# An adaLN block (attention and FP4 feed-forward) on eight cores: new instruction lists for every engine, finer waits, idle transposes

## The chip, the cores and the metric

The kernel runs on the 8 cores of one Trainium2 chip. Each core works on its own 4 of the 32 batches and on all weights; the cores exchange nothing. The metric is the device time of the slowest core in microseconds. Engines in the profile are PE (TensorE; PEld is its weight loads), DVE (VectorE), ACT (ScalarE), POOL (GpSimd) and SP (SyncE, which only issues DMAs here); a q behind a name is an engine's queue of issued DMAs.

## The reference

```python
mod = (silu(c) @ wmod).reshape(32, 6, 1, -1)        # sa, ca, ga, sb, cb, gb
ga = sign(ga) * max(abs(ga), 0.25)                  # gb the same
h = layernorm(x) * (1 + ca) + sa                    # x: 32 x 256 x 128
q, k, v = ((h @ W + b).reshape(b, 16, 8, 256) for W, b in ...)
attn = softmax(einsum('bhdt,bhds->bhts', k, v) * temperature)
x = x + ga * einsum('bhdt,bhts->bhds', q, attn)
h = layernorm(x) * (1 + cb) + sb
x = x + gb * fp4_linear(silu(fp4_linear(h, w_gate)) * fp4_linear(h, w_up), w_down)   # 128 -> 352 -> 128
```

The reshape cuts each 256 x 128 projection into 16 heads of 8 rows by 256 columns. `fp4_linear` quantises both operands in blocks of 16 along the last axis: the block's largest magnitude over 6 is the scale, the quotient is rounded to the FP4 grid and multiplied back.

## The kernel before

A core holds 4 batches (b = 0 to 3) of 256 rows, as two halves (a = 0, 1) of 128 partitions. Everything is in SBUF at once; the program is five lists of calls, one per engine, written out by hand. There is no scheduler: what stands in an engine's list runs in that order, and every handover between engines is a semaphore.

**Attention.** `stats1_rows`, `variance1` (with the mean), `rstd1_pow` and `normalise1` give xn; PE transposes it (`x_transpose`), `h_out` scales and shifts it, and `kv_proj` and `q_proj` project. `k_hi`, `v_hi`, `k_lo`, `v_lo` on DVE split k and v in two parts each. Batch 0 gets its stacked operands from PE by selection matrices (`first_stacks`, `stack_out`); batches 1 to 3 by a way through DRAM: four `store_split`, then one `load_v_stack` and four `load_k_stack`, whose destinations hold zeros elsewhere (`zero_k`, eight memsets of 128 x 1024, and `zero_q`, two, L516 to L525). For each head j = 0 to 15 there are `scores` on PE (two matmuls into one of four PSUM banks), `max_one` on DVE (L880), `exps` on ACT (L700, two exps with row sums) and the head's share of `mix` on PE. `scores(b, j)` waits until the exps have freed the bank four heads earlier. The row sums are inverted (`row_sums_inv`, for the last batch in four parts, `row_sums_inv_part`) and multiplied into q (`q_scaled`, `q_scaled_part`).

**Feed-forward.** `gate1`, `residual1`, `stats2_rows`, `variance2`, `rstd2_pow` and `scaled_norm2`, `shifted_norm2` give h2, which is quantised on DVE and POOL (`h2_max`, scale, recip, y, exponent, magic, add, sub, rescale). PE transposes it (`h2_transpose`), ACT copies it (`h2T_out`), PE makes gate and up projections, ACT the tanh, DVE `silu` and `times_up`; each half of the 352-wide hidden layer is quantised by the same nine steps (`hid_max_half` to `hid_rescale_half`; L399 is y, L406 add, L412 sub, L418 rescale), transposed (L1399), copied (`hidT_out`, L740) and multiplied by the gated down weights (`down_proj`, L1412). `residual2` (L351) and `store_out` end a batch. The same nine steps quantise the weights in three parts (`ff_max` to `ff_rescale`, `ff_transpose`, `ff_out`).

**Around the change.** A wait is a call of its own ahead of the instruction, and nearly every semaphore counts batches:

```python
def wait_stacks(eng, b):
    if b > 0:
        eng.wait_ge(stack_loaded[b % 2], (b + 1) // 2 * LOADS * 16)
```

So the first scores of a batch wait for all five loads of the stack. xn, hT, var, nm and rstd have one buffer each, and PSUM is eight banks: four of scores and `bank_0` to `bank_3`. Idle transposes of the identity (`warm_up`, 30 in the head, and `keep_warm(8)` and `keep_warm(10)` near the end, L1200) do no work for the result. The list of the last batch on DVE reads:

```python
hid_exponent_half(3, 1); hid_magic_half(3, 0); residual2(2); hid_magic_half(3, 1); hid_add_half(3, 1)
hid_sub_half(3, 0); hid_rescale_half(3, 0); hid_rescale_half(3, 1); residual2(3)
```

## Time and profile before

| | us |
|---|---|
| three runs, slowest core | 132.86, 134.9, 135.07; median 134.9 |
| span of the slowest core in the profiled execution (core 1) | 131.7 |
| span of the fastest core in it (core 3) | 126.7 |
| median time less the slowest span | 3.2 |
| busy on core 1: PE, DVE, ACT, POOL | 99.4, 109.4, 76.9, 66.8 |

The span goes from the first to the last instruction of a core. The profiled execution has no time of its own in the list, so the last line but one is the difference of two executions. Busy shares average over stages that have different limits, and must be read by stage.

### The profile page before, as it was taken

Reading aid. Unit: us, or ns where it says so; the run is one execution under the profiler, and the core shown is the slowest. Engines: PE = TensorE matmul, PEld = TensorE weight load, DVE = VectorE, ACT = ScalarE, POOL = GpSimd, SP = SyncE. Lnnn points to the kernel's source line nnn. Section 1 sums busy time; section 2 is a strip of 40 time slices with the busy share of each in tenths; the row PEclk is TensorE's granted clock in tenths of the full one; section 3 lists DMA queues with packets and bytes.
Section 4 is the critical chain, followed back from the end, with each engine's and each line's share of the span. In section 5 each row is a group of like instructions: output and inputs, shape, how many; then the busy total and the mean of one; then the engine's idle time right before and its main releaser. Section 6 shows DMA issues by size and latency. Waiting matters only on the chain.

```text
span 131.5 us, 2864 instructions; the slowest of 8 cores (126.7 to 131.7 us)
## 1 busy us (share of the span) xinstructions
PE 99.2 (75%) x619; PEld 64.9 (49%) x619; DVE 109.8 (84%) x256; ACT 77.5 (59%) x296; POOL 66.3 (50%) x102
## 2 busy tenths in 40 slices
PE   4932999758879799859998569994886448798271
PEld 4922847536558354534455434552434227566260
DVE  1989689999875859898779999899999999597901
ACT  0330116899994999999899898897421202122020
POOL 6866407964820200487214056447579697394500
PEclk9997579985556999995999999999689975799985
DMA  2980000272918839272930000000000100100101
GB/s 52 214 250 0 2 0 0 82 243 55 260 47 272 284 73 254 47 231 94 252 68 0 0 5 5 0 0 0 0 2 7 40 0 0 36 4 2 40 0 40
DMA packets 9340, 9.74 MB, mean 74 GB/s; under 512 B 870, under 2 KB 8680, under 8 KB 9324
## 3 DMA queue, kind: packets, MB, share of 16 engines
q1 hardware_dynamic: 9036, 9.43, 25.9%
q10 hardware_dynamic: 288, 0.13, 0.3%
q14 instruction: 11, 0.09, 0.3%
q8 instruction: 5, 0.08, 0.2%
HBM read 5.89 MB, written 3.68 MB: 73 GB/s over the span
## 4 chain that ended last, share of the span: by engine, by line
PE 23%; ACT 23%; DVE 21%; issue 19%; POOL 7%; DMA 3%; DVEq 1%; SPq 0%; POOLq 0%; ACTq 0%
ACT probs L700 20%; PE score_ps L1275 5%; DVE neg_max L880 4%; PE bank L1334 4%; PE bank L1295 3%; DMA x_in<-x 3%; DVE xn L276 3%; PE bank L1412 2%; PE score_ps L1227 2%; PE score_ps L1412 2%; DVE h L1118 2%; PE bank L1316 1%; POOL hid_q L418 1%; POOL hid_q L399 1%; DVE hid_mag L851 1%
## 5 line engine op out<-in xcount | busy, mean ns | idle before, releaser
L700 ACT ACTIVATE probs<-score_ps,neg_max 128x256 f32<-128x256 f32 x128 | 59.0, 508 | 3.8 <-DVE neg_max L880 3.5
L880 DVE TENSOR_REDUCE neg_max<-score_ps 128x2 f32<-128x512 f32 x64 | 42.0, 678 | 5.0 <-PE score_ps L1275 5.0
L700 ACT ACTIVATION_READ_ACCUMULATOR probs<-score_ps,neg_max 128x1 f32 x128 | 30.8, 241 | 0.0
L1275 PE MATMUL score_ps<-v_stack,k_stack 128*128 128x256 f32 x96 | 23.3, 338 | 4.1 <-ACT probs L700 3.8
L1275 PEld LDWEIGHTS score_ps<-v_stack,k_stack 128*128 128x128 f32 x96 | 15.2, 201 | 16.7 <-issue 15.7
L1334 PE MATMUL bank<-probs,q_z 128*32 128x256 f32 x256 | 20.1, 408 | 3.2 <-DVE q_z L971 1.8
L1334 PEld LDWEIGHTS bank<-probs,q_z 128*32 128x32 f32 x256 | 6.2, 113 | 10.0 <-issue 6.8
L1275 PE MATMUL score_ps<-first_kv 32*128 32x256 f32 x32 | 8.6, 398 | 2.6 <-ACT probs L700 1.9
L740 ACT ACTIVATE hid_T<-bank 118x384 f32<-118x384 f32 x6 | 2.8, 490 | 11.9 <-PE bank L1399 11.7
L542 POOL TENSOR_TENSOR rstd<-var,minus_half 128x2 f32<-128x2 f32 x4 | 2.9, 735 | 12.2 <-DVE var L892 12.2
L1387 PE MATMUL bank<-wgu_T,h_T 128*128 128x352 f32 x12 | 5.7, 595 | 3.9 <-DVE silu_g L1029 3.9
L1275 PEld LDWEIGHTS score_ps<-first_kv 32*128 32x128 f32 x32 | 5.6, 245 | 5.6 <-issue 5.5
L1193 PE MATMUL bank<-ident 128*128 128x128 f32 x30 | 6.8, 422 | 1.9 <-POOL ident L503 1.9
L516 POOL MEMSET k_stack<- 128x1024 f32 x8 | 7.3, 950 | 0.0
L1412 PE MATMUL bank<-wd_gated,hid_T 118*128 118x128 f32 x36 | 6.1, 331 | 1.6 <-ACT hid_T L740 1.6
L1193 PEld LDWEIGHTS bank<-ident 128*128 128x128 f32 x30 | 6.3, 229 | 1.9 <-issue 1.9
L533 POOL TENSOR_TENSOR rstd<-var,minus_half 128x2 f32<-128x2 f32 x4 | 2.9, 730 | 8.0 <-DVE var L892 8.0
L1295 PE MATMUL bank<-w_in,hT 128*128 128x256 f32 x16 | 6.7, 518 | 0.0
L1412 PEld LDWEIGHTS bank<-wd_gated,hid_T 118*128 118x128 f32 x36 | 5.5, 237 | 2.4 <-issue 2.4
L399 POOL TENSOR_TENSOR hid_q<-hid,hid_rs 128x352 f32<-128x352 f32 x6 | 5.0, 841 | 2.2 <-DVE hid_rs L1086 2.2
L406 POOL TENSOR_TENSOR hid_q<-hid_q,hid_mag 128x352 f32<-128x352 f32 x4 | 3.6, 891 | 4.7 <-DVE hid_mag L851 4.7
L555 POOL TENSOR_TENSOR q_z<-q_T,inv_sum 128x128 f32<-128x128 f32 x6 | 2.3, 412 | 6.7 <-DVE inv_sum L957 6.6
(145 smaller groups left out, 208.3 us busy)
## 6 DMA issues: line engine op xcount, KB each, us to landing
split_dram<-kv_hi SPq DMA_DIRECT2D x6, 256.0 KB, 2.7
split_dram<-kv_lo SPq DMA_DIRECT2D x6, 256.0 KB, 3.1
v_stack<-split_dram SPq DMA_DIRECT2D x3, 512.0 KB, 4.3
k_stack<-split_dram SPq DMA_DIRECT2D x12, 128.0 KB, 4.5
mod_bc<-mod_dram SPq DMA_DIRECT2D x4, 256.0 KB, 4.1
x_in<-x SPq DMA_DIRECT2D x4, 128.0 KB, 3.5
out<-out_t SPq DMA_DIRECT2D x4, 128.0 KB, 1.7
w_ff<-w_ffn SPq DMA_DIRECT2D x2, 192.0 KB, 4.4
```

Source lines behind the costliest of these rows:

```text
L276: ve.tensor_scalar(xn[:, a, :], x_in[:, b % NX, a, :], nm1[:, a:a + 1], rstd1[:, a:a + 1], ALU.add, ALU.mult).then_inc(xn_made, 1)
L399: ve.tensor_tensor(blocks16(hid_q[:, cols]), blocks16(hid[:, cols]), spread16(hid_rs[:, blocks]), ALU.mult)\
L406: ve.tensor_tensor(hid_q[:, cols], hid_q[:, cols], hid_mag[:, cols], ALU.add).then_inc(hid_half[a], 1)
L516: nc.gpsimd.memset(k_stack[p][:, i * R:(i + 1) * R, :].bitcast(F32), 0.0).then_inc(k_zeroed[p], 1)
L700: nc.scalar.activation(probs[p][:, h, a, :], score_ps[:, j % 4, a, :], ACT.Exp, bias=neg_max[:, p, n:n + 1], accum_out=row_sum[:, p, h, a: ...
L880: nc.vector.tensor_reduce(neg_max[:, b % 2, 2 * j:2 * j + 2 * heads], score_ps[:, banks, :, :].rearrange("p b a n -> p (b a) n"), AX.X, AL ...
L1193: nc.tensor.transpose(bank_q[0][:, 0:128], ident[:, :], ident[:, :])
L1275: done = nc.tensor.matmul(score_ps[:, j % 4, a, :], k_rows, v_rows, start=True, stop=True)
L1295: nc.tensor.matmul(cols, hT[:, a * 128:(a + 1) * 128], w_in[:, 0:2 * D], start=True, stop=False, skip_group_check=True)
L1334: done = nc.tensor.matmul(bank_mix[32 * g:32 * g + 32, 0:T], q_z[p][:, a, g, r, :], probs[p][:, R * g + r, a, :], start=(i == 0), stop=(i ...
L1387: nc.tensor.matmul(bank_up[b][a][:, 0:FF], h2_T[:, 128 * a:128 * a + 128], wgu_T[:, 1, :], start=True, stop=True).then_inc(up_ps_made[a], 1)
L1412: done = nc.tensor.matmul(bank_down[b][:, a * D:(a + 1) * D], hid_T[:, a, t, :], wd_gated[b % 2][:, t, :], start=(t == 0), stop=(t == HT - 1))
```

## The change

The program is written anew as five new lists with the same operations of the reference. What changes:

- **Order of the heads.** Within a group of four, heads come mostly as 2, 1, 0, 3. A semaphore for each load of a k stack (`k_loaded[b][r]`) replaces the count of all five: four heads wait for the quarter that they read.
- **Buffers.** xn and hT have two buffers each; var, nm, rstd and inv_sum one per batch. `split_dram` has a part for each batch. The eight PSUM banks are one tensor, and tables such as `Q_BANK` name the bank of each use.
- **Waits.** An instruction carries its last wait itself (`_wait_ge`), PE's first of a group too; waits that an earlier one implies are left out; each operation has a semaphore of its own.
- **Work that moves.** Four of the eight `zero_k` and one `zero_q` go from POOL to ACT; `q_out(1)` to (3), `h_out(2)`, `ff_out(0)`, (1) and `h2T_out(0)` from ACT to DVE. From POOL to DVE go `h2_scale(0)`, `h2_y(0)`, `h2_sub(0)`, (2), `h2_add(3)`, `h2_rescale(3)`, `gate_down_weights(2)`, (3), and of the hidden halves `hid_add(1,1)`, (2,1), (3,0), `hid_y(1,1)`, (2,1), (3,0), `hid_sub(1,0)`, (2,1), (3,1), `hid_scale(2,0)`, (3,0). From DVE to POOL go `ff_scale(0)`, `ff_y(0)`, (1), `ff_add(0)`, (1), `ff_rescale(2)`, `h2_add(0)`, `h2_scale(3)`, `residual1(0)`, the four `q_scaled_part`, `hid_add(0,1)`, `hid_sub(1,1)`, (2,0), and `hid_rescale(3,1)`.
- **Idle transposes.** 34 in the head, 14 in batch 0 and at the step to batch 1, and pairs in pauses from there to the end.
- **The end.** `residual2(3)` and its store are cut into halves; batches are finished in the order 0, 2, 1, 3.

```diff
-        stack_loaded = [sem(f"stack_loaded{i}") for i in range(2)]
+        k_loaded = [None] + [[sem(f"k_loaded{b}_{r}") for r in range(R)] for b in range(1, NB)]
...
-            def keep_warm(n):
-                pe.wait_ge(gated_made, NB)
+            def keep_warm(n, k):
+                first = nc.tensor.transpose(banks[:, k, 0:128], ident[:, :], ident[:, :])
...
+                if b == 0:
+                    first = nc.tensor.matmul(to[:, 0, :], first_kv[rows, 0, g, 0:128], first_kv[rows, 1, g, :], start=True, stop=True)
...
-                if b == 0 and j < G:
-                    pe.wait_ge(first_stack[j], 1)
-                elif j == 0:
-                    wait_stacks(pe, b)
-                if b * H + j > 3:
-                    pe.wait_ge(exped, 2 * (b * H + j - 3))
...
+            pe.wait_ge(v_loaded[1], 16); pe.wait_ge(k_loaded[1][0], 16); scores(1, 2)._wait_ge(exps_done, 12)
+            keep_warm(2, 6); scores(0, 12)._wait_ge(exps_done, 13); q_proj(3); scores(1, 1)._wait_ge(exps_done, 14)
```

The head on POOL, before (k_stack rows of L520 zero the selection matrices that lie in its memory, those of L516 zero the stack itself, xn is the normalised x of batches 1 and 2):

```order
L520 MEMSET k_stack 128x1024 x2
L508 MEMSET b_pad 128x384
L509 MEMSET ones_r 128x256
L524 MEMSET q_z 128x1024
L525 MEMSET q_z 128x1024
L533 TENSOR_TENSOR rstd<-var,minus_half 128x2 [waits var1_made,const_made]
L516 MEMSET k_stack 128x1024 x4
L533 TENSOR_TENSOR rstd<-var,minus_half 128x2 [waits var1_made,xn_made]
L282 TENSOR_SCALAR w_sc<-w_am 128x24 [waits ff_fp41]
L276 TENSOR_SCALAR xn<-x_in,nm,rstd 128x128 [waits rstd1_made,nm1_made,xT_made]
L276 TENSOR_SCALAR xn<-x_in,nm,rstd 128x128
```

and after:

```order
L348 MEMSET k_stack 128x1024 [waits make_ident_done]
L348 MEMSET k_stack 128x1024
L352 MEMSET b_pad 128x384
L356 MEMSET ones_r 128x256
L360 TENSOR_TENSOR rstd<-var,minus_half 128x2 [waits variance1_done] x2
L365 TENSOR_SCALAR xn<-x_in,nm,rstd 128x128 [waits mean1_done,rstd1_pow_done]
L366 TENSOR_SCALAR xn<-x_in,nm,rstd 128x128
L371 MEMSET k_stack 128x1024
L243 TENSOR_SCALAR w_sc<-w_am 128x24 [waits ff_max_done]
L247 TENSOR_TENSOR w_ff<-w_ff,w_rs 128x384 [waits ff_recip_done]
L243 TENSOR_SCALAR w_sc<-w_am 128x24 [waits ff_max_done]
```

The four zeroings between the first two pows are now one behind xn, and the two of q_z are gone from here. In their place stand a scale and a product of the weight quantisation.

The end of DVE's list before, from the second half of batch 3's scale on (hid_* are the hidden layer's tiles, out_t the result of a batch):

```order
L282 TENSOR_SCALAR hid_sc<-hid_am 128x22 [waits hid_half1]
L1086 RECIPROCAL hid_rs<-hid_sc 128x22 [waits hid_half1]
L399 TENSOR_TENSOR hid_q<-hid,hid_rs 128x352 [waits hid_half1,hidT_ps_made1]
L846 TENSOR_SCALAR hid_mag<-hid_q 128x352 [waits hid_half0]
L846 TENSOR_SCALAR hid_mag<-hid_q 128x352 [waits hid_half1]
L851 TENSOR_SCALAR hid_mag<-hid_mag 128x352 [waits hid_half0]
L351 TENSOR_TENSOR out_t<-bank,x 128x256 [waits down_made0,down_made1,out_stored0]
L851 TENSOR_SCALAR hid_mag<-hid_mag 128x352 [waits hid_half1]
L406 TENSOR_TENSOR hid_q<-hid_q,hid_mag 128x352 [waits hid_half1]
L412 TENSOR_TENSOR hid_r<-hid_q,hid_mag 128x352 [waits hid_half0]
L418 TENSOR_TENSOR hid_q<-hid_r,hid_sc 128x352 [waits hid_half0]
L418 TENSOR_TENSOR hid_q<-hid_r,hid_sc 128x352 [waits hid_half1]
```

and after, from its first half of the same step:

```order
L243 TENSOR_SCALAR hid_sc<-hid_am 128x22 [waits pool_hid_rescale_done,hid_max_done] x2
L875 RECIPROCAL hid_rs<-hid_sc 128x22 [waits dve_hid_scale_done] x2
L247 TENSOR_TENSOR hid_q<-hid,hid_rs 128x352 [waits hid_transpose_done,hid_recip_done] x2
L657 TENSOR_SCALAR hid_mag<-hid_q 128x352 [waits dve_hid_y_done] x2
L661 TENSOR_SCALAR hid_mag<-hid_mag 128x352 [waits hid_exponent_done] x2
L894 TENSOR_TENSOR hid_q<-hid_q,hid_mag 128x352 [waits hid_magic_done] x2
L904 TENSOR_TENSOR hid_r<-hid_q,hid_mag 128x352 [waits dve_hid_add_done]
L904 TENSOR_TENSOR hid_r<-hid_q,hid_mag 128x352
L247 TENSOR_TENSOR hid_q<-hid_r,hid_sc 128x352 [waits dve_hid_sub_done]
L922 TENSOR_TENSOR out_t<-banks,x 128x256 [waits out_stored0,down_proj_done]
L922 TENSOR_TENSOR out_t<-banks,x 128x256
L917 TENSOR_TENSOR wd_gated<-wd_T,mod_bc 118x384
```

Nearly all steps of batch 3 now follow one another here in both halves, `x2` in a row being the two halves. The residuals of batches 2 and 1 (L922) and the gated weights of batch 3 (L917) stand behind the rescale; the halved residual of batch 3 follows them.

The end of PE's list before (L1399 transposes the quantised hidden layer, L1412 is the down projection, L1200 the idle transposes):

```order
L1412 MATMUL bank<-wd_gated,hid_T 128x128 x2
L1200 MATMUL bank<-ident 128x128 [waits gated_made]
L1200 MATMUL bank<-ident 128x128 x9
L1399 MATMUL score_ps<-ident,hid_q 118x128 [waits hid_half0,hid_made0]
L1399 MATMUL score_ps<-ident,hid_q 118x128 x2
L1399 MATMUL score_ps<-ident,hid_q 118x128 [waits hid_half1,hid_made1]
L1399 MATMUL score_ps<-ident,hid_q 118x128 x2
L1412 MATMUL score_ps<-wd_gated,hid_T 128x128 [waits hidT_made0,wd_gated_made,silu_made1]
L1412 MATMUL score_ps<-wd_gated,hid_T 128x128 x2
```

and after:

```order
L1065 MATMUL banks<-ident 128x128
L1067 MATMUL banks<-ident 128x128
L1174 MATMUL banks<-ident,hid_q 118x128 [waits dve_hid_rescale_done]
L1174 MATMUL banks<-ident,hid_q 118x128 x2
L1065 MATMUL banks<-ident 128x128
L1067 MATMUL banks<-ident 128x128
L1174 MATMUL banks<-ident,hid_q 118x128 [waits pool_hid_rescale_done]
L1174 MATMUL banks<-ident,hid_q 118x128 x2
L1182 MATMUL banks<-wd_gated,hid_T 128x128 [waits dve_gate_down_weights_done,hidT_out_done]
L1182 MATMUL banks<-wd_gated,hid_T 128x128 x2
L1182 MATMUL banks<-wd_gated,hid_T 128x128 [waits hidT_out_done]
L1182 MATMUL banks<-wd_gated,hid_T 128x128 x2
```

The ten idle transposes in one row are now pairs; the first halves' transposes are followed by one such pair (L1065, L1067) ahead of the second half's.

## Rows read from the trace of the kernel before

**Rows 1.** Span and mean granted TensorE clock, two of eight cores.

```profile
core 1: 131.7 us, clock 0.852
...
core 3: 126.7 us, clock 0.906
```

**Rows 2.** Busy time by stage; the columns stand in its first line.

```profile
core 1: us, PE busy (x) PEld busy (x) DVE busy (x) ACT busy (x) POOL busy (x), PEclk, DMA share, GB/s
...
11.30:21.60 10.30, 10.12 (x42) 7.32 (x42) 8.54 (x29) 2.60 (x5) 3.60 (x7) 0.70 0.00 1
21.60:42.30 20.70, 16.28 (x65) 11.79 (x64) 17.46 (x37) 18.01 (x74) 11.21 (x15) 0.67 0.55 155
42.30:91.70 49.40, 40.57 (x356) 22.32 (x356) 45.34 (x104) 46.95 (x199) 20.02 (x34) 1.00 0.30 86
91.70:115.10 23.40, 16.61 (x72) 10.68 (x73) 21.17 (x54) 4.47 (x12) 17.52 (x23) 0.74 0.04 13
115.10:131.70 16.60, 9.91 (x59) 7.87 (x58) 8.80 (x20) 2.26 (x5) 4.77 (x7) 0.81 0.05 16
```

```profile
core 3: us, PE busy (x) PEld busy (x) DVE busy (x) ACT busy (x) POOL busy (x), PEclk, DMA share, GB/s
90.60:112.20 21.60, 15.57 (x75) 9.45 (x76) 20.85 (x54) 4.84 (x12) 17.09 (x23) 0.84 0.04 14
112.20:126.70 14.50, 7.72 (x57) 6.08 (x55) 8.47 (x21) 1.96 (x5) 5.24 (x7) 1.00 0.06 19
```

**Rows 3.** Tile xn on VectorE and GpSimd, and GpSimd's timeline in the head.

```profile
L276 POOL TENSOR_SCALAR xn<-x_in,nm,rstd x6: 441/447/644, 15.0 to 26.4; 128x128 f32<-128x128 f32 x6
L276 DVE TENSOR_SCALAR xn<-x_in,nm,rstd x2: 3279/3377/3475, 7.7 to 8.0; 128x128 f32<-128x128 f32 x2
```

```profile
7.46 3.62 POOL L516 MEMSET k_stack<- 128x1024 f32 x4
```

**Rows 4.** Timeline of ScalarE and TensorE between batch 0 and 1 (start, us, what).

```profile
41.65 0.39 ACT L719 ACTIVATE q_T<-bank 128x256 f32<-128x256 f32 x1 [1.79 <-PE bank L1317]
42.27 0.48 ACT L700 ACTIVATE probs<-score_ps,neg_max 128x256 f32<-128x256 f32 x1
```

```profile
37.17 0.77 PE L1275 MATMUL score_ps<-v_stack,k_stack 128*128 128x256 f32 x2 [1.25 <-ACT probs L700]
```

**Rows 5.** Tile probs: the 128 exps.

```profile
L700 ACT ACTIVATE probs<-score_ps,neg_max x128: 448/497/694, 21.6 to 91.3; 128x256 f32<-128x256 f32 x128
```

**Rows 6.** Timeline of VectorE at the last max, and the subtractions of tile hid_mag.

```profile
90.02 0.68 DVE L880 TENSOR_REDUCE neg_max<-score_ps 128x2 f32<-128x512 f32 x1
90.62 0.40 DVE L841 TENSOR_REDUCE h_am<-h 128x16 f32<-128x256 f32 x1
...
91.19 0.50 DVE L1029 SCALAR_TENSOR_TENSOR silu_g<-tanh_g,bank 128x352 f32<-128x352 f32 x1
91.62 0.24 DVE L851 TENSOR_SCALAR hid_mag<-hid_mag 128x352 bf16<-128x352 bf16 x1
```

```profile
L412 POOL TENSOR_TENSOR hid_r<-hid_q,hid_mag x5: 846/895/1000, 87.2 to 123.2; 128x352 bf16<-128x352 f32 x5
...
L412 DVE TENSOR_TENSOR hid_r<-hid_q,hid_mag x3: 518/908/987, 104.3 to 123.0; 128x352 bf16<-128x352 f32 x3
```

**Rows 7.** Timelines of the tail: TensorE, VectorE, and VectorE of core 3.

```profile
100.57 1.42 PE L1376 MATMUL bank<-wgu_T,h_T 128*128 128x352 f32 x4 [1.16 <-ACT h_T L727]
...
112.89 2.68 PE L1376 MATMUL score_ps<-wgu_T,h_T 128*128 128x352 f32 x4 [0.95 <-ACT h_T L727]
```

```profile
115.11 0.52 DVE L1029 SCALAR_TENSOR_TENSOR silu_g<-tanh_g,score_ps 128x352 f32<-128x352 f32 x1 [0.38 <-ACT tanh_g L733]
...
129.17 0.42 DVE L351 TENSOR_TENSOR out_t<-score_ps,x 128x256 f32<-128x256 f32 x1 [4.11 <-PE score_ps L1412]
```

```profile
124.20 0.42 DVE L351 TENSOR_TENSOR out_t<-score_ps,x 128x256 f32<-128x256 f32 x1 [3.08 <-PE score_ps L1412]
```

**Rows 8.** Idle transposes by line; DMAs of tile out_t and of the stacks.

```profile
L1200 PE MATMUL bank<-ident 128*128 128x128 f32 x18 | 2.3, 272 | 0.0
```

```profile
DMA to landing us min/median/max: 1.7/1.7/1.8
```

```profile
k_stack<-split_dram SPq DMA_DIRECT2D x12, 128.0 KB, 4.5
```

1669 lines of the change are left out of this document (756 added, 913 removed).

## The prediction

> **What bounds the kernel now.** I began with the cores side by side [rows 1]. All eight run the same instructions, yet core 1 needs 131.7 us and core 3 only 126.7, at mean TensorE clocks of 0.852 and 0.906. All other rows are of core 1 unless they name another. The runs before have a median of 134.9, so about 3.2 us lie around the slowest span; I sum the span and add that.
>
> Then busy time by stage [rows 2]. The edges are the first exp at 21.6, the 35th exp at 42.3, the end of the last exp at 91.7 [rows 4, 5], and the third batch's silu at 115.1 [rows 7]. Up to 21.6 no engine is full for long: a head of dependent steps. From 42.3 to 91.7 ScalarE (ACT) is busy for 46.95 of 49.4 us: attention goes at the pace of its exps, which take 0.448 at least. Between 91.7 and 115.1 VectorE (DVE) is busy for 21.17 of 23.4: the feed-forward tail is its own. At the end DVE waits 4.11 us for TensorE (PE) [rows 7].
>
> The third column was PE's clock [rows 2]: 0.67 in 21.6 to 42.3, 1.00 up to 91.7, then 0.74 and 0.81. On core 3 the last two are 0.84 and 1.00. Before the fall in the tail PE stood idle for 1.16 us and longer between short groups. Four matmuls of one form take 1.42 us at 100.57 and 2.68 at 112.89 [rows 7], that is 2.4 and 1.2 GHz.
>
> **The head.** DVE's two normalisations of x, begun at 7.7, take 3.28 and 3.48 us and end at 11.2, just after the fourth of POOL's zeroings (7.46 to 11.08) [rows 3]. The change moves them: four of k_stack's eight zeroings and one of q_z's two go to ACT, and behind variance1(0) POOL has two pows, one normalisation pair and one zeroing. The second pow becomes ready at about 6.8; with 0.7 for it, 0.9 for the pair (0.447 each [rows 3]) and 0.9 for the zeroing (3.62 / 4) POOL is free at 9.3. If DVE is starved until then, its normalisation ends there, 1.9 us earlier; if it is not held at all, at about 8.3.
> The Trainium skill, SBUF — State Buffer, section Who interferes with whom, says that VectorE and GpSimd share one port pair, and that whoever issues first has it for the whole instruction. By it DVE would have waited for one memset of 0.9 us, not for four in a row, and the head would come to 8.4; the row contradicts it, so the sum goes by the row.
> Behind it some is given back: steps of the weight quantisation now stand between k_hi(0) and k_lo(0) on DVE (0.9), and ten idle transposes ahead of kv_proj(0) (1.3 us, from 18 in 2.3 [rows 8]; twice that at half clock). PE pauses less long before them and may keep its clock (0.70 in 11.3 to 21.6 [rows 2]). ACT's zeroings are four exps wide: bounds 0.45 and 1.8 each; ACT was busy for only 2.60 of these 10.3 us, and just the last stands right ahead of the copies of the first stacks. First exp 18.5 to 22.0; I take a gain of **1.3**.
>
> **Batch 0 and the step to batch 1.** From 21.6 to 42.3 pass 20.7 us, though 34 exps need 15.3 at 0.45. The hole is at 39.8 to 42.3: ACT waits 1.79 us for q_proj(2) and copies twice [rows 4], while PE runs kv_proj(2) and q_proj(2) at half clock amid the scores. Afterwards q_out(1) to (3), h_out(2) and ff_out(0), (1) are DVE's, the projections come earlier, and the scores wait for a quarter of the stack. DVE then has, from the first max to the 17th, 16 maxes at 0.60 (90.02 to 90.62 [rows 6]) and about 25 smaller operations, by their starts 14.4 us; ACT has 15.8; held by POOL now and then, 16 in all: a gain of 4.7. PE was busy for 16.28 us at 0.67, some 11 us at full clock; the new list has about 2 more, so 13 at full clock, which hides, and 25 at half, which gains nothing and loses up to 4. I lie between, nearer to the held clock, since the list spreads PE's work more evenly: **2.5**.
>
> **The rest of attention.** From 42.3 to 91.7 94 exps need 42.3. Afterwards ACT has 2.6 us of other work there, sum 44.9; DVE 47 maxes, 28.2, and 15.3 of others, with 2.4 of contention 45.9. Both are near their ends, so handovers show: bounds 0 and 3.5, I take **1.0**. The third batch's stack is stored only after 32 scores; a stack lands in 4.5 us [rows 8] and some 12 us remain, so it is hidden; with that cover gone it costs 1 to 4.
>
> **The tail up to silu(3).** 23.4 us, on core 3 21.6 [rows 2]: a held clock is worth at least 1.8. By starts on DVE (352 columns 0.43, at 91.19 to 91.62 [rows 6]) the work behind the last max sums to 16.0 before and 17.2 after: DVE takes hid_y, hid_add, hid_sub and gate_down_weights(2) from POOL and loses steps of batches 0 and 1 that now come earlier. That costs 1.2. It spares detours: a subtraction is 0.895 on POOL, 0.52 on DVE alone and 0.908 on DVE next to POOL [rows 6]. With fewer POOL operations beside it I give 0.9 back. Net **1.5**, bounds -1.5 and 4.
>
> **The last chain.** From silu(3) at 115.1 to the last rescale at 129.17 - 4.11 = 125.06 pass 9.95 us, passing between DVE and POOL. The new list leaves POOL one rescale; DVE's starts sum to 7.1, with 0.5 of waits on its own results 7.6. Gain 2.3; I take **2.0**. From there to the end 6.6 us, on core 3 126.7 - (124.20 - 3.08) = 5.6 [rows 1, 7]. The clock gives 1.0, the halved last residual 0.2; POOL's rescale costs 0.3. A wait is new: residual2(1) now stands behind hid_rescale(3,0), and residual2_half(3,0) needs its store landed, 1.7 us after issue [rows 8], about when down_proj(3,0) is done: 0 to 0.5. Behind it are queued only the other half and the last stores. Gain **0.8**.
>
> **Idle transposes, PE's waits.** A pair costs 0.26 at full clock [rows 8] and hurts only if the real group falls due inside it. About 25 pairs lie in the tail, mostly in pauses like the 0.95 ahead of 112.89 [rows 7]: taken at 0, at worst 3. No row parts a wait ahead of a matmul from one carried by it; of that 0.95 an ACT copy fills about 0.4, so it saves 0 to 0.3 per group, on a dozen groups. I take 0 and leave it in the lower end.
>
> **Sum.** 1.3 + 2.5 + 1.0 + 1.5 + 2.0 + 0.8 = 9.1 off 131.7: span 122.6, time 125.8. I forecast **126**.
>
> **The rivals.** (A) The clock is not held: a pair adds little. For it, the fall with PE busy for 16.28 of 20.7; against it, 1.00 with 40.57 of 49.4. Then batch 0 gains 0, tail and end 1.0 less each, the head 0.5 less: 9.1 - 5.0 = 4.1, time **130.8**.
> (B) Stacks late: SP issues in strict order, load_k_stack(1,..) stands behind POOL's third zeroing, store_mod behind batch 2's stores. One landing missed costs 4.5: **130.3**. For it: PE waited 1.25 us at 37.17 [rows 4]; against it: from then on there is slack.
> (C) Slower: DVE is the bound and gets more. Some fifteen operations come to it behind the last max, net 3 us; beside POOL each goes from 0.52 to 0.908 [rows 6], 15 x 0.4 = 6 more. With batch 0 gaining nothing, 131.7 + 3 + 6 - 1.3 - 2.0 = 137.4, time **140.6**. It decides once 352-wide operations average over 0.8 in the tail. Against it: POOL has fewer operations there to hold it with.
> (D) No change: what PE gains is spent waiting for DVE, and only the head and the chain gain what a heavier DVE takes: **134**.
>
> **Chances.** Forecast 0.55 (122 to 129), A 0.17, B 0.13, D 0.10, C 0.05. About 2% either way, 132.2 and 137.6, is what a measurement tells from no change. Faster: the forecast, A and B, less 0.02 where A and B meet: 0.83. Slower: C, 0.05. Within: 0.12. The range is 121 (the lower end of the terms) to 132 (A and B with their spread).
>
> **What would show it.** Right: the normalisation ends by 9.5; the 35th exp starts before 38; the clock is over 0.95 in both tail stages; silu(3) to the last rescale is under 8; the last wait is about 3. Wrong: a clock of 0.50 for 8 us of batch 0; ACT idle over 2 us while PE waits for a stack; 352-wide operations over 0.8; or DVE idle over 3 us between the last exp and silu(3), which would say that handovers, not DVE's sum, set the tail.

## The result

The changed kernel takes 116.97 us in the median (116.45 to 117.42, 4 runs), the kernel before 134.99 (132.86 to 137.85, 4 runs). The ratio is 0.8755, with a 95% interval of 0.8687 to 0.8824: 12.4% faster. The forecast was 126 us in a range of 121 to 132. The sign was right, the size was half of what came, and the time lies below the range. An execution on eight cores can fall into a slower state, some per cent longer: medians and lowest and highest times in this document are over all executions, ratios over the others alone, and the profiled executions of e1, e2 and e5 are of the slower state.

The cores of the profiled execution, and the busy time of the slowest in six stages, with the columns of [rows 2]:

```profile
core 5: 115.7 us, clock 0.890
...
core 7: 111.7 us, clock 0.939
```

```profile
core 5: us, PE busy (x) PEld busy (x) DVE busy (x) ACT busy (x) POOL busy (x), PEclk, DMA share, GB/s
0.00:7.23 7.23, 4.33 (x24) 4.09 (x24) 3.75 (x17) 3.47 (x5) 5.58 (x15) 1.00 0.67 136
7.23:16.82 9.59, 9.37 (x58) 7.39 (x59) 9.15 (x33) 7.39 (x13) 7.58 (x13) 1.00 0.46 143
16.82:40.28 23.46, 21.70 (x76) 16.20 (x75) 19.39 (x35) 16.83 (x70) 11.15 (x15) 0.54 0.37 107
40.28:86.05 45.77, 42.67 (x376) 25.37 (x378) 43.48 (x105) 45.54 (x197) 23.62 (x40) 0.98 0.35 93
86.05:102.47 16.42, 13.81 (x109) 9.96 (x102) 16.42 (x56) 4.21 (x12) 7.91 (x13) 1.00 0.03 9
102.47:115.70 13.23, 9.25 (x68) 7.57 (x66) 8.77 (x27) 2.33 (x5) 3.28 (x4) 0.94 0.10 30
```

The edges are the end of the first normalisation, the first exp, the 35th exp, the end of the last exp, silu(3) and the end. Beside [rows 2], three things stand out. The clock is 1.00 between the normalisation and the first exp, where it was 0.70. It is 0.54 in batch 0, which is longer than before (23.46 us against 20.7). And from 86.05 to 102.47 DVE is busy for 16.42 of 16.42 us, where it was busy for 21.17 of 23.4 [rows 2]: the stage is shorter by 7.0 us, and DVE has no idle time in it.

The chain of work that ended last, by engine, on the page of the profile:

```profile
DVE 52%; PE 23%; ACT 10%; DMA 5%; issue 3%; SPq 2%; DVEq 0%
```

The tail and the last chain agree closely between the cores of a kernel, so they can be compared where total times scatter; the first exp and batch 0 differ by some us from core to core. This table holds means over the eight cores of one profiled execution each (kernel by kernel), read from the timelines of DVE and ACT: the start of the first exp, then the us from there to the 35th exp, on to the start of the last max, to silu(3) (the first silu of the last batch), to the end of DVE's last rescale, and to the end. Under it stand, for the two kernels and the best, the lowest and highest core.

```
kernel                    first exp  to 35th  to last max  to silu(3)  to rescale  to end  span
before                       21.3     20.5      48.0        24.3         9.1        6.2   129.3
  lowest to highest       20.1-22.3 20.0-21.0 47.7-48.9   23.4-25.1    8.9-9.9    5.6-7.3
changed                      17.0     20.8      44.6        18.2         7.2        5.9   113.6
  lowest to highest       16.6-17.3 19.4-23.5 43.6-46.0   18.2-18.2    7.2-7.2    5.7-6.0
e5 changed again             17.2     20.2      44.4        18.2         7.2        5.9   113.1
e1 PE's waits apart          17.4     20.7      44.2        18.2         7.4        7.1   115.0
e2 all waits apart           17.7     20.9      44.8        19.4         7.5        5.9   116.3
e3 tail without idle         17.8     19.9      44.0        18.5         8.4        6.5   115.1
e7 four operations on POOL   17.2     20.4      43.9        19.4         7.2        5.9   114.0
e14 three undone             17.2     21.0      45.0        20.4         8.2        6.5   118.3
e9 fillers on POOL           17.0     21.2      43.9        20.8         9.0        6.1   117.9
e4 three zeroings first      19.1     19.0      43.9        18.2         7.2        5.9   113.4
e11 before, zeroings later   19.2     21.5      48.2        24.9         9.4        6.3   129.4
e12 batch 0 without idle     17.0     19.3      44.2        18.2         7.2        6.0   111.9
e6 pauses filled             17.0     19.5      43.7        18.2         7.2        6.1   111.7
e10 more pauses filled       17.0     18.3      44.5        18.2         7.2        5.4   110.6
  lowest to highest       16.7-17.6 17.7-18.6 43.5-46.0   18.2-18.2    7.2-7.2    5.3-5.6
e8 before, idle transposes   20.6     21.1      47.9        25.1         9.1        6.7   130.5
e13 before, eight on DVE     20.9     21.0      48.2        25.0         8.8        5.8   129.7
```

By these means the change took 15.6 us from the span: 4.3 ahead of the first exp, -0.3 in batch 0, 3.3 in the rest of attention, 6.1 in the tail, 1.9 in the last chain and 0.3 at the end. The row of the kernel before is one execution: e8 and e13 have its head unchanged, with first exps at 20.6 and 20.9, and e5 has the changed head again, with 17.2, so the 4.3 may be 3.4.

### The profile page after: what moved, and what is told of

Its sections match the earlier page's. It is cut to its first block, busy times and chain, and to the rows that moved or that the text cites. A ratio compares the mean times of both kernels' runs of the same rounds, so it can differ in the third digit from the quotient of the medians.

```text
span 115.7 us, 2231 instructions; the slowest of 8 cores (111.7 to 115.7 us)
## 1 busy us (share of the span) xinstructions
PE 101.1 (87%) x699; PEld 70.6 (61%) x699; DVE 101.0 (87%) x265; ACT 79.8 (69%) x295; POOL 59.1 (51%) x95
## 4 chain that ended last, share of the span: by engine, by line
DVE 52%; PE 23%; ACT 10%; DMA 5%; issue 3%; SPq 2%; DVEq 0%
DVE neg_max L764 13%; ACT probs L576 5%; ACT probs L578 5%; PE banks L1147 4%; DMA b_raw<-b_rows 4%; PE banks L1086 3%; PE banks L1125 3%; DVE w_mag L657 3%; DVE hid L865 3%; PE banks L1121 3%; DVE hid_am L870 2%; DVE hid_q L894 2%; DVE hid_q L247 2%; DVE silu_g L851 2%; PE banks L1096 2%
## 5 line engine op out<-in xcount | busy, mean ns | idle before, releaser
L764 DVE TENSOR_REDUCE neg_max<-banks 128x2 f32<-128x512 f32 x64 | 41.7, 678 | 3.7 <-PE banks L1122 3.0
L576 ACT ACTIVATE probs<-banks,neg_max 128x256 f32<-128x256 f32 x64 | 33.8, 528 | 6.8 <-DVE neg_max L764 6.6
L578 ACT ACTIVATE probs<-banks,neg_max 128x256 f32<-128x256 f32 x64 | 33.9, 530 | 0.0
L1125 PE MATMUL banks<-v_stack,k_stack 128*128 128x256 f32 x48 | 18.5, 390 | 3.0 <-ACT probs L578 2.8
L1147 PE MATMUL banks<-probs,q_z 128*32 128x256 f32 x256 | 18.2, 392 | 0.4 <-POOL q_z L485 0.3
L1125 PEld LDWEIGHTS banks<-v_stack,k_stack 128*128 128x128 f32 x48 | 9.7, 201 | 13.7 <-ACT probs L578 11.7
L1067 PE MATMUL banks<-ident 128*128 128x128 f32 x83 | 17.9, 316 | 0.0
L578 ACT ACTIVATION_READ_ACCUMULATOR probs<-banks,neg_max 128x1 f32 x64 | 16.9, 264 | 0.0
L576 ACT ACTIVATION_READ_ACCUMULATOR probs<-banks,neg_max 128x1 f32 x64 | 16.5, 258 | 0.0
L1126 PE MATMUL banks<-v_stack,k_stack 128*128 128x256 f32 x48 | 13.9, 294 | 0.0
L1065 PE MATMUL banks<-ident 128*128 128x128 f32 x45 | 12.0, 290 | 1.8 <-POOL ident L342 1.8
L1067 PEld LDWEIGHTS banks<-ident 128*128 128x128 f32 x83 | 13.0, 168 | 0.3 <-issue 0.3
L1126 PEld LDWEIGHTS banks<-v_stack,k_stack 128*128 128x128 f32 x48 | 9.8, 204 | 0.1
L1065 PEld LDWEIGHTS banks<-ident 128*128 128x128 f32 x45 | 6.6, 146 | 2.9 <-POOL ident L342 1.8
L1086 PE MATMUL banks<-w_in,hT 128*128 128x256 f32 x16 | 6.6, 511 | 1.1 <-DVE hT L768 0.9
L1121 PE MATMUL banks<-first_kv 32*128 32x256 f32 x16 | 6.6, 488 | 0.0
```

The costliest lines, as they stand in the source:

```text
L576: first = nc.scalar.activation(probs[p][:, h, 0, :], scores_of(j)[:, 0, :], ACT.Exp, bias=neg_max[:, p, n:n + 1], accum_out=row_sum[:, p, ...
L578: nc.scalar.activation(probs[p][:, h, 1, :], scores_of(j)[:, 1, :], ACT.Exp, bias=neg_max[:, p, n + 1:n + 2], accum_out=row_sum[:, p, h, 1 ...
L764: return nc.vector.tensor_reduce(neg_max[:, b % 2, 2 * j:2 * j + 2], scores_of(j), AX.X, ALU.max, negate=True).then_inc(max_one_done, 1)
L1065: first = nc.tensor.transpose(banks[:, k, 0:128], ident[:, :], ident[:, :])
L1067: nc.tensor.transpose(banks[:, k, 0:128], ident[:, :], ident[:, :])
L1086: head_one = nc.tensor.matmul(to, hT[b % len(hT)][:, a * 128:(a + 1) * 128], w_in[:, 0:2 * D], start=True, stop=False, skip_group_check=True)
```

## The experiments

**The head.** On the profiled core the normalisation is over at 7.23 us, the first exp starts at 16.82. Of tile xn, from the core's answer, and POOL's zeroing from its timeline:

```profile
L695 DVE TENSOR_SCALAR xn<-x_in,nm,rstd x1: 342/342/342, 6.6 to 6.6; 128x128 f32<-128x128 f32 x1
L696 DVE TENSOR_SCALAR xn<-x_in,nm,rstd x1: 341/341/341, 6.9 to 6.9; 128x128 f32<-128x128 f32 x1
```

```profile
7.51 0.95 POOL L371 MEMSET k_stack<- 128x1024 f32 x1
```

Each takes 0.34 us where they took 3.28 and 3.48 [rows 3]; the zeroing comes after both. They also begin at 6.6 us, where they began at 7.7 [rows 3]. In the kernel before, seven of the eight cores were held through all four zeroings, as core 1 was; core 0 got in after two:

```profile
L276 DVE TENSOR_SCALAR xn<-x_in,nm,rstd x2: 1493/1590/1687, 8.5 to 8.8; 128x128 f32<-128x128 f32 x2
```

Two experiments move the zeroings alone.

e4, in POOL's list:

```diff
-rstd1_pow(0)._wait_ge(variance1_done, 1); rstd1_pow(1)._wait_ge(variance1_done, 2)
-pool.wait_ge(mean1_done, 2); normalise1(1)._wait_ge(rstd1_pow_done, 2); zero_k(0, 2)
+rstd1_pow(0)._wait_ge(variance1_done, 1); zero_k(0, 2); zero_k(1, 2); zero_q(0); rstd1_pow(1)._wait_ge(variance1_done, 2)
+pool.wait_ge(mean1_done, 2); normalise1(1)._wait_ge(rstd1_pow_done, 2)
```

> The changed kernel with three zeroings of 128 x 1024 on GpSimd (two of the k stacks, one of q_z; 0.9 us each) put right behind the first pow, where VectorE's first normalisation of x becomes ready. Theory (VectorE's two normalisations are held until the last of a row of zeroings is through): they end at about 9.0 instead of 7.2, the first exp starts 1.8 to 2.5 us later than 16.8, total 118.5 to 119.5 us. Rival (VectorE gets in behind one zeroing): they end at 7.6 to 8.0 and the total is up by 0.5 to 1.0 us. Second rival (the head is hidden anyway, batch 0 takes up what it loses): first exp later by 2 us but total within 0.5 us of 117.0.

Timelines of its core 1, POOL and DVE:

```profile
7.00 1.09 POOL L391 MEMSET q_z<- 128x1024 f32 x1
```

```profile
7.12 1.05 DVE L695 TENSOR_SCALAR xn<-x_in,nm,rstd 128x128 f32<-128x128 f32 x1
7.37 0.87 DVE L696 TENSOR_SCALAR xn<-x_in,nm,rstd 128x128 f32<-128x128 f32 x1
```

The normalisation ends at 8.24, 0.15 behind the end of the row of zeroings; on the eight cores it ends at 8.2 to 9.4 us (6.5 to 7.3 in the changed kernel). Here DVE became ready only in the third zeroing, so this run shows one held instruction, not a row of them. The first exp comes 2.1 us later in the mean, but between 17.6 and 21.8. What parts the cores is TensorE's pause. Core 0 waited 3.00 us for xn and had a clock of 0.74 up to its first exp at 21.78; core 1 had a pause of 1.47 us there and no fall, and started at 17.58. Of core 0, PE's timeline and the window up to the first exp:

```profile
9.49 0.47 PE L1072 MATMUL banks<-ident,xn 128*128 128x128 f32 x1 [3.00 <-DVE xn L696]
```

```profile
9.49:21.78 12.29, 12.26 (x58) 10.11 (x59) 9.37 (x32) 6.43 (x11) 7.38 (x13) 0.74 0.16 52
```

So a normalisation 1.2 us later cost the first exp 4.2 us (core 0 against core 1): the delay, and the clock lost in the pause. The total was 118.04 us (116.46 to 120.37), with a ratio to before of 0.8775 (0.8699 to 0.8851), which does not part from the change's. The theory's times (118.5 to 119.5) did not come. The mean span is 113.4 us, where the changed kernel's is 113.7, as the second rival said: batch 0 went faster here (19.0 against 20.8 in the mean), above all on cores 1 and 2, which kept their clock in it (17.1 and 16.8 us). Nothing here shows that the edit brought this about.

e11 does it the other way round, in the kernel before:

```diff
 rstd1_pow(0)
-for n in range(4):
-    zero_k(1, n)
 rstd1_pow(1); ff_scale(1); normalise1(1)
+for n in range(4):
+    zero_k(1, n)
```

> The kernel before with GpSimd's four zeroings of the second k stack moved behind its second pow, ff_scale(1) and normalise1(1), nothing else changed. Theory (VectorE's normalisation is held by that row, and the pause that follows costs TensorE its clock): normalisation over at 8.4 instead of 11.2 to 12.1 us, clock 1.00 in 12 to 16 us, first exp 3.5 to 4.5 us earlier (17 to 18 instead of 20.1 to 22.3), total 131 to 132 us. Rival 1, by the prediction's sum for the head (a gain of 1.3 of which most is given back): first exp 19.5 to 21 us, total 133 to 134. Rival 2 (what is gained in the head is lost at the first stack): first exp earlier by 3 us or more, 35th exp not.

The normalisation ends at 8.3 to 9.1 us (10.3 to 12.1 before), the two take 0.60 us together on core 0, and the clock is 1.00 from there to the first exp on that core and on core 4. On the other six it is 0.72 to 0.85 (on core 7 it fell at 10 us for some 3 us), where the theory had 1.00. Of core 0:

```profile
7.70 0.60 DVE L276 TENSOR_SCALAR xn<-x_in,nm,rstd 128x128 f32<-128x128 f32 x2 [0.45 <-POOL rstd L533]
```

The first exp is 2.1 us earlier (19.2 against 21.3), total 132.9 us, ratio 0.9844 (0.9757 to 0.9931). That is less than the theory said (3.5 to 4.5) and more than rival 1 did (19.5 to 21 us for the first exp); the total is rival 1's. Of the 2.1 us, 1.0 is lost again in batch 0 (21.5 against 20.5), and in the profiled execution the mean span is no shorter than before (129.4 against 129.3). Four moved calls are worth 2.1 of the 4.3 us in the head, or 1.4 against the head of e8. The rest has no run of its own: statistics of x a microsecond earlier, and ACT, POOL and DVE sharing the zeroings and the first copies (ACT is busy for 7.39 of 9.59 us, it was for 2.60 of 10.3 [rows 2]).

**Batch 0 and the clock.** The changed kernel's PE on core 5, then on core 3, and at the same place on core 1 of e4:

```profile
17.16 0.27 PE L1122 MATMUL banks<-first_kv 32*128 32x256 f32 x1
18.33 1.03 PE L1086 MATMUL banks<-w_in,hT 128*128 128x256 f32 x2 [0.90 <-DVE hT L768]
```

```profile
17.42 0.70 PE L1086 MATMUL banks<-w_in,hT 128*128 128x256 f32 x2
```

```profile
19.10 0.70 PE L1086 MATMUL banks<-w_in,hT 128*128 128x256 f32 x2 [0.89 <-DVE hT L768]
```

and core 1's window from the first to the 35th exp:

```profile
17.58:34.67 17.09, 14.75 (x80) 10.70 (x79) 16.92 (x37) 16.02 (x70) 9.93 (x14) 1.00 0.48 147
```

On core 5 the pair of matmuls behind a pause of 0.90 us takes 1.03 us, at 1.2 GHz, and the clock stays there for some 24 us (18.6 to 42.5), with PE busy for 21.70 of 23.46 us: batch 0 takes 23.46 us. Core 3 had no pause there, kept 2.4 GHz until a pause of 0.64 us at 24, and took 19.4. Core 1 of e4 had the same pause as core 5, of 0.89 us, and its clock did not fall: 17.1 us. Core 4 of e9, whose edit does not touch batch 0, kept its clock too: 16.84 us. So a pause of this length may cost the clock or may not, and what is at stake is 2 to 6 us.

e12 takes out idle transposes that stand in batch 0 at half clock:

```diff
-scores(0, 14)._wait_ge(exps_done, 9); keep_warm(10, 6)
+scores(0, 14)._wait_ge(exps_done, 9)
...
-keep_warm(2, 6); scores(0, 12)._wait_ge(exps_done, 13)
+scores(0, 12)._wait_ge(exps_done, 13)
...
-scores(1, 0)._wait_ge(exps_done, 16); keep_warm(2, 6)
+scores(1, 0)._wait_ge(exps_done, 16)
```

> The changed kernel without the fourteen idle transposes that stand between the scores of batch 0 and those of batch 1 up to the first mix (ten, two and two). Theory (batch 0 runs at TensorE's pace at half clock, where each costs 0.21 us, and they come too late to hold the clock): the 35th exp 1 to 2.5 us earlier than in the changed kernel at the same first exp, so 18 to 21 us from the first to the 35th instead of 19.4 to 23.5, total 115 to 116.5 us. Rival (they bring the clock back sooner, or hold it afterwards): the clock stays at 0.50 beyond 42 us on some cores and the total is 117 us or more.

Batch 0 takes 19.3 us in the mean (18.4 to 20.3), 0.9 to 1.5 less than in the two profiles of the changed kernel; total 116.19 us, ratio to before 0.8601 (0.8522 to 0.8681), just below the change's interval. As the theory said: at that place they are a cost.

e6 fills the pauses instead (four more transposes ahead of the first of x):

```diff
-kv_proj(2)._wait_ge(dve_h_out_done, 1)
+keep_warm(8, 6); kv_proj(2)._wait_ge(dve_h_out_done, 1)
...
-pe.wait_ge(v_lo_done, 3); kv_proj(3)._wait_ge(act_h_out_done, 3)
+pe.wait_ge(act_h_out_done, 3); keep_warm(6, 7); kv_proj(3)._wait_ge(v_lo_done, 3)
```

> The changed kernel with idle transposes put into TensorE's own pauses of the head and of batch 0: four more ahead of the first transpose of x, eight ahead of kv_proj(2) (a pause of 0.9 us for h_out), six ahead of kv_proj(3) (0.6 us). Theory (batch 0 is slow only because those pauses let the clock fall to 0.50; once held, it goes at ScalarE's pace): clock 0.95 or more from 17 to 40 us, 17 us from the first to the 35th exp (19.4 to 23.5 in the changed kernel), total 111 to 113 us. Rival 1 (the clock falls at full load, whatever stands in the pauses): 116.5 to 118 us. Rival 2 (what is gained in batch 0 is waited away at batch 1's stacks): 35th exp before 36 us, but the last max no earlier than 80 us.

Total 115.42 us (114.53 to 116.68) against 116.69 (115.91 to 119.12) for the changed kernel on the same chip (e5). The intervals of the ratios overlap (0.8407 to 0.8902 against 0.8653 to 0.8909), so the totals alone do not part the two; batch 0 takes 19.5 us in the mean against 20.2. The clock is 1.00 up to 23.7 us on the slowest core and then falls after all, for 6.9 us, behind pauses of 0.27 and 0.29 us; six others fall at 24.4 to 25.9, for 3.4 us. Core 1 kept its clock to 36.0, and its batch 0 took 17.7 us. So the theory's 17 us was nearly reached on the one core where its condition held, and missed on the rest (19.1 to 20.8). The total is below rival 1's 116.5, and the last max is at 80.2 us in the mean against 81.8 in e5, so the gain was kept and not waited away, as rival 2 had it.

> The changed kernel itself, on the chip of this group of runs, for the others to be compared with. Expected 116.5 to 118.0 us; from the last max to the last batch's first silu 18.2 us on every core, from there to the last rescale of VectorE 7.2, from there to the end 5.7 to 6.0; the 35th exp between 36 and 40.5 us, by core.

The median and the stages of e5 came as expected, but for core 5, whose first exp was late (19.3 us) and whose end took 6.2; single times lay outside the expected 116.5 to 118.0 on both sides.

e10 keeps what e6 added and fills those pauses too, takes eight of e12's ten out, and has a third output buffer:

```diff
-x_transpose(3)._wait_ge(pool_normalise1_done, 3); scores(0, 7)._wait_ge(exps_done, 4)
-scores(0, 10)._wait_ge(exps_done, 5); q_proj(1)._wait_ge(dve_q_out_done, 1)
-scores(0, 9)._wait_ge(exps_done, 6); ff_transpose(0)._wait_ge(ff_rescale_done, 1)
+x_transpose(3)._wait_ge(pool_normalise1_done, 3); keep_warm(3, 5); scores(0, 7)._wait_ge(exps_done, 4)
+scores(0, 10)._wait_ge(exps_done, 5); keep_warm(3, 5); q_proj(1)._wait_ge(dve_q_out_done, 1)
+scores(0, 9)._wait_ge(exps_done, 6); keep_warm(2, 5); ff_transpose(0)._wait_ge(ff_rescale_done, 1)
...
-scores(0, 14)._wait_ge(exps_done, 9); keep_warm(10, 6)
+scores(0, 14)._wait_ge(exps_done, 9); keep_warm(2, 6)
...
-residual2_half(3, 0)._wait_ge(out_stored[1], 16)
+residual2_half(3, 0)._wait_ge(down_proj_done, 7)
```

> The run with a held batch 0 carried on: besides its idle transposes, three ahead of scores(0,7), three ahead of q_proj(1) and two ahead of ff_transpose(0) (pauses of 0.3 us in which its clock fell at 24 us after all), eight of the ten ahead of scores(0,13) taken out, and a third output buffer, so that the last residual waits for no store. Theory: clock 0.95 or more up to 40 us on most cores, first to 35th exp 17 to 18 us, the last stretch 5.5 us instead of 5.9; total 112 to 114 us. Rival (no filling of pauses this short holds it; clock 0.50 from about 24 us again): 115 to 116 us, first to 35th exp 19 to 21 us.

Its slowest core, batch 0 and a part of it:

```profile
16.91:35.47 18.56, 17.21 (x90) 13.12 (x89) 17.56 (x35) 16.58 (x70) 11.24 (x15) 0.86 0.51 139
28.00:36.00 8.00, 6.93 (x31) 5.39 (x28) 7.41 (x16) 7.50 (x34) 4.94 (x7) 0.64 0.37 117
```

114.15 us (113.29 to 114.94), ratio to before 0.8481 (0.8423 to 0.8540): an interval wholly below the change's, and the fastest kernel of the study. Batch 0 takes 17.7 to 18.6 us on every core. The clock still falls, at about 30 us, for some 7 us, on this core at a pause of 0.81 us for an exp:

```profile
30.03 0.45 PE L1121 MATMUL banks<-first_kv 32*128 32x256 f32 x1 [0.81 <-ACT probs L578]
```

The theory's clock of 0.95 up to 40 us did not come (0.86 to 0.94 in batch 0), and its 112 to 114 us was just missed; the rival's 19 to 21 us did not come either. How much of the step from 19.5 to 18.3 us is due to the filled pauses and how much to the eight transposes taken out was not parted. The end is 0.5 us shorter, since the last residual waits for PE alone.

**The tail: what DVE loses in and between its instructions.** DVE's timeline behind the last max, in the changed kernel, to be read against [rows 6, 7]:

```profile
84.24 0.68 DVE L764 TENSOR_REDUCE neg_max<-banks 128x2 f32<-128x512 f32 x1
84.84 0.60 DVE L857 SCALAR_TENSOR_TENSOR h<-h_c,rstd,mod_bc 128x128 f32<-128x128 f32 x2
...
97.60 0.28 DVE L657 TENSOR_SCALAR h_mag<-h_q 128x256 int16<-128x256 int16 x1
97.80 0.17 DVE L243 TENSOR_SCALAR hid_sc<-hid_am 128x22 f32<-128x22 f32 x1
...
102.47 0.51 DVE L851 SCALAR_TENSOR_TENSOR silu_g<-tanh_g,banks 128x352 f32<-128x352 f32 x1
```

From the last max to silu(3) pass 18.2 us, the same on all cores within 0.02 us. The same stretch of the kernel before on core 1, and of the changed one on core 5, with the columns of [rows 2]:

```profile
90.02:115.11 25.09, 17.69 (x88) 11.19 (x89) 22.85 (x59) 5.59 (x15) 17.82 (x24) 0.76 0.04 12
```

```profile
84.24:102.47 18.23, 15.62 (x136) 10.84 (x128) 18.23 (x62) 6.03 (x19) 8.75 (x15) 1.00 0.02 8
```

DVE was idle for 2.2 us and is for none. The rest lies inside its instructions. I compared each with the short ones of its own kind in the same trace. In the kernel before, 14 are more than 0.15 us longer (13 on core 6), each beside one of POOL's, by 5.5 us in all; these are three of them, and the short form of the last two takes 0.33 us:

```profile
93.26 0.78 DVE L846 TENSOR_SCALAR h_mag<-h_q 128x256 int16<-128x256 int16 x1 [0.22 <-POOL h_q L364]
...
109.77 0.74 DVE L846 TENSOR_SCALAR hid_mag<-hid_q 128x352 int16<-128x352 int16 x1
111.96 0.89 DVE L846 TENSOR_SCALAR hid_mag<-hid_q 128x352 int16<-128x352 int16 x1
```

In the changed kernel one is left, of 0.6 us, on every core. So of the 6.9 us on these two cores, 4.9 are held instructions that are gone and 2.2 idle time that is gone, less 0.2 of added work. Which part of the change does it? e1 and e2 undo the carried waits, on PE and on the four engines:

```diff
-scores(1, 2)._wait_ge(exps_done, 12)
+pe.wait_ge(exps_done, 12); scores(1, 2)
```

> The changed kernel with TensorE's 109 carried waits written as instructions of their own ahead of the group; all else the same. Theory, as in the prediction (carried waits of TensorE are worth nothing): within 0.5% of the changed kernel's 117.0 us, so 116.4 to 117.6. Rival: a wait of its own delays the weight load behind it by about 0.1 us at each of some 40 handovers on the path, so 119 to 121 us, with TensorE's idle time before the scores (3.0 us in the changed kernel) up by 2 us or more.

> The changed kernel with all 470 carried waits (TensorE, VectorE, ScalarE, GpSimd) written as instructions of their own. Theory (the gain in the tail came from less contention with GpSimd, not from cheaper waits): at most 1% over 117.0, so up to 118.2 us, and the stretch from the last max to the last batch's first silu stays at 18.2 to 18.7 us. Rival (before, issue was 17 to 19% of the chain and is 3% after, because of the carried waits): plus 4 us or more, 121 to 125 us, the tail stretch 20 us or more, and issue over 10% of the chain again.

e1: 119.13 us (117.48 to 120.25), ratio 0.8794 (0.8660 to 0.8928), which does not part from the change's, though the median lies above the theory's 116.4 to 117.6. The tail does not move, the chain grows by 0.2, and the end by 1.2 us. That end is not PE's. DVE's last residual stands behind the new wait for the store of batch 1, whose landing took 2.6 to 3.3 us on the eight cores instead of 1.8; of e1's core 1, and its DMA issues:

```profile
110.69 0.49 DVE L939 TENSOR_TENSOR out_t<-banks,x 128x128 f32<-128x128 f32 x2 [2.63 <-DMA out<-out_t]
```

```profile
q8 instruction: 1, 0.02, 0.9%
...
out<-out_t SPq DMA_DIRECT2D x2, 128.0 KB, 2.9
```

The changed kernel has no such transfer of queue q8 in its last 8 us. e2 has one, but on every core it starts some 2 us away from the issue of these stores, and they landed in 1.7 to 1.8. That fits a delay by the transfer; it was not tried by itself. TensorE's idle time before the scores, by which the rival was to show, is 4.7 us on e1's slowest core against 3.0, but the rest of attention took no longer (44.2 against 44.6).

e2: 120.56 us (118.98 to 122.15), ratio 0.8887 (0.8756 to 0.9018). This does not part from the change's either, and the profiled slowest core owes 4 us to a late head. The tail grows by 1.2 us, the chain by 0.3, issue is 14% of the longest chain instead of 3%. Of the 1.2 us, 0.5 are idle time between DVE's instructions (19.00 busy of 19.51 on core 0); the held ones stay as they were. Both expectations of e2 hold in part and fail in part: in the stages the waits are worth 1.5 us, more than the theory's 0.5 in the tail and less than the rival's 4 us. For PE alone they are worth next to nothing on the path, as forecast.

e3 takes out the 27 calls of `keep_warm(2, ..)` behind the last mix:

```diff
-keep_warm(2, 4); hid_transpose(1, 1)._wait_ge(pool_hid_rescale_done, 3)
+hid_transpose(1, 1)._wait_ge(pool_hid_rescale_done, 3)
```

> The changed kernel without the 27 pairs of idle transposes behind the last batch's mix. Theory: TensorE's clock falls to 0.5 for part of the tail; VectorE bounds the stretch up to the last batch's first silu, so that stays at 18.2 us (at most 19), and the end, where TensorE is on the path, grows by 1 to 2 us: 118.0 to 119.0 us. Rival 1 (the real groups alone hold the clock): clock over 0.9 behind 86 us and 116.5 to 117.5 us. Rival 2 (the held clock is what made the tail short): the tail stretch grows to 20 us or more, 120 to 123 us.

On core 0, tail, chain and end:

```profile
80.44:99.06 18.62, 13.16 (x103) 7.67 (x95) 18.32 (x62) 5.92 (x18) 9.12 (x15) 0.90 0.03 8
99.06:107.99 8.93, 5.91 (x30) 4.25 (x28) 7.44 (x22) 1.44 (x3) 2.25 (x4) 0.83 0.00 0
107.99:114.40 6.41, 4.03 (x18) 3.26 (x18) 1.71 (x5) 0.98 (x2) 0.64 (x1) 0.73 0.20 63
```

119.22 us (117.53 to 119.78). The theory holds in its stages, and its total of 118 to 119 was just missed: 0.3 us more in the tail, where DVE hides PE, and 1.8 behind it, where PE is on the path.

e8 puts 32 idle transposes into the tail of the kernel before:

```diff
-down_proj(0, 1); h2_transpose(2)
+down_proj(0, 1); keep_warm(6); h2_transpose(2)
...
-up_proj(2, 1); hid_transpose(1, 0); hid_transpose(1, 1); down_proj(1, 0); down_proj(1, 1); h2_transpose(3)
+up_proj(2, 1); keep_warm(6); hid_transpose(1, 0); keep_warm(4); hid_transpose(1, 1); keep_warm(4)
+down_proj(1, 0); down_proj(1, 1); keep_warm(12); h2_transpose(3)
```

> The kernel before with 32 idle transposes in TensorE's pauses of the tail (ahead of h2_transpose(2), around hid_transpose(1,0) and (1,1), and ahead of h2_transpose(3)), nothing else changed. Theory: its clock is held in the tail on all cores; the stretch from the last max to the third silu becomes 23.4 us on all cores (23.4 to 25.1 before), from there to the last rescale 8.9 (8.9 to 10.0), so 1 to 2.5 us off the slowest core: 132.5 to 134 us. Rival (the held clock is most of the change's 18 us): under 128 us. Second rival (idle transposes delay the real groups as much as they help): 135 us or more.

134.5 us, ratio 1.0101 (0.9911 to 1.0290): nothing gained. Core 7's clock was 0.87 in its tail, which took 25.72 us:

```profile
90.37:116.09 25.72, 19.26 (x121) 14.23 (x122) 22.49 (x59) 5.61 (x15) 18.00 (x25) 0.87 0.04 11
```

The theory fell: the clock was 0.87 to 0.93 instead of 0.75 to 0.85, and the stretch took 23.9 to 25.9 us, where it had taken 23.4 to 25.1. The second rival comes nearest, that idle transposes delay the real groups as much as they help. The prediction's reading of [rows 2], that core 3's tail is shorter for its clock, is not refuted by this. In the kernel before, the three cores with 0.85 took 23.4 us, and the five with 0.75 to 0.79 took 24.6 to 25.1; DVE's idle time in it was 0.75 us on the three and 1.9 to 2.4 on the others. In e8, too, 0.93 goes with 23.9 to 24.7 and 0.87 with 25.7 to 25.9.

e7 gives four of DVE's operations of 352 columns back to POOL:

```diff
-hid_y(2, 1)._wait_ge(hid_recip_done, 6); hid_y(2, 0)._wait_ge(hid_transpose_done, 4)      (DVE)
-hid_add(2, 1)._wait_ge(hid_magic_done, 5); hid_add(2, 0)._wait_ge(hid_magic_done, 6)      (DVE)
+hid_y(2, 1)._wait_ge(hid_recip_done, 6); hid_y(2, 0)._wait_ge(hid_transpose_done, 4)      (POOL)
+hid_add(2, 1)._wait_ge(hid_magic_done, 5); hid_add(2, 0)._wait_ge(hid_magic_done, 6)      (POOL)
```

> The changed kernel with four operations of 352 columns of the third batch's quantisation (two quotients hid_y, two hid_add) given back from VectorE to GpSimd. Theory (the tail is short because VectorE no longer passes work to and fro with GpSimd and is not held by it): although VectorE has 1.9 us less of work, the stretch from the last max to the last silu grows from 18.2 to 20 to 22 us, total plus 2 to 4 us. Rival, by the prediction's own sum (work behind the last max is what counts, contention 0.9 in all): the stretch shrinks to 16.5 to 18 us or stays.

DVE is busy for 17.9 us of the stretch instead of 18.2, and the stretch takes 19.4. The sign is the theory's, the size below its 20 to 22; the rival's shorter stretch did not come. 117.39 us in all. DVE stands idle for 1.5 us there, in two waits for POOL; the four operations' own time, 1.9 us by their starts, is gone from its list, but three instructions beside POOL are held, by 1.9 us in all, where one was, by 0.6. The total does not part from the changed kernel's.

e9 leaves every list's own order alone and adds work that nobody waits for, on POOL in its two idle stretches:

```diff
-h2_y(3)._wait_ge(h2_recip_done, 4)
+h2_y(3)._wait_ge(h2_recip_done, 4); fill(0, 5)
...
-hid_rescale(2, 0)._wait_ge(pool_hid_sub_done, 4); hid_rescale(3, 1)
+hid_rescale(2, 0)._wait_ge(pool_hid_sub_done, 4); fill(5, 9); hid_rescale(3, 1)
```

> The changed kernel with nine additions of 352 columns on GpSimd that nobody needs (into the dead probs of the third batch), five behind h2_y(3), where GpSimd is idle for 4.6 us, and four behind hid_rescale(2,0), where it is idle again; no wait of any engine hangs on them. Theory (an operation on GpSimd holds VectorE's own operations beside it): the stretch from the last max to the last batch's first silu grows from 18.2 to 19.5 to 21 us and the one from there to the last rescale from 7.2 to 8.5 to 9.5 us, the int16 operations from 0.29 us to 0.6 or more, total plus 2.5 to 5 us. Rival (only handovers between the engines cost, work beside it does not): 18.2 and 7.2 us stay, total within 0.5 us.

121.77 us (120.48 to 122.06), ratio 0.9017 (0.8934 to 0.9100); the tail takes 2.5 us more, the chain 1.8. POOL's and DVE's timelines on core 0:

```profile
97.83 4.25 POOL L494 TENSOR_TENSOR probs<-w_mod 128x352 f32<-128x352 f32 x5
```

```profile
97.92 0.84 DVE L663 TENSOR_SCALAR h_mag<-h_q 128x256 int16<-128x256 int16 x1
98.68 0.74 DVE L243 TENSOR_SCALAR hid_sc<-hid_am 128x22 f32<-128x22 f32 x1
99.34 0.21 DVE L667 TENSOR_SCALAR h_mag<-h_mag 128x256 bf16<-128x256 bf16 x1
99.47 0.28 DVE L881 RECIPROCAL hid_rs<-hid_sc 128x22 f32<-128x22 f32 x1
99.67 0.79 DVE L932 TENSOR_TENSOR h_q<-h_q,h_mag 128x256 f32<-128x256 f32 x1
100.39 0.74 DVE L243 TENSOR_SCALAR hid_sc<-hid_am 128x22 f32<-128x22 f32 x1
101.04 0.41 DVE L840 TENSOR_TENSOR h_r<-h_q,h_mag 128x256 bf16<-128x256 f32 x1
101.38 0.28 DVE L881 RECIPROCAL hid_rs<-hid_sc 128x22 f32<-128x22 f32 x1
101.58 0.79 DVE L247 TENSOR_TENSOR h_q<-h_r,h_sc 128x256 f32<-128x256 bf16 x1
```

Beside five fillers just five of DVE's instructions are held, one for each: 0.28 becomes 0.84, 0.17 becomes 0.74 twice (22 columns), 0.36 becomes 0.79 twice. That is 2.56 us, the 2.5 of the stage, and DVE is idle for none of it: the theory's bounds for both stretches held. The reciprocals between them stay at 0.28.

The Trainium skill, SBUF — State Buffer, section Who interferes with whom, says that the engine that issues first has the shared pair for its whole instruction; and that a VectorE instruction with one SBUF input outside the two-port modes does not contend at all. The nine rows agree. What the kernel before shows in [rows 3], seven of eight cores held through four zeroings in a row and one through two, goes beyond one instruction, and there the measurement decides.

e13 gives eight of POOL's operations to DVE in the kernel before:

```diff
-h2_sub(3); hid_scale_half(2, 1)
+h2_sub(3); hid_scale_half(2, 0); hid_scale_half(2, 1)
...
-hid_y_half(2, 0); hid_exponent_half(2, 0)
+hid_y_half(2, 0); hid_y_half(2, 1); hid_exponent_half(2, 0)
...
-hid_add_half(2, 0); hid_sub_half(2, 0); silu(3, 0)
+hid_add_half(2, 0); hid_add_half(2, 1); hid_sub_half(2, 0); hid_sub_half(2, 1); silu(3, 0)
```

and so for batch 3. 

> The kernel before with eight of GpSimd's operations of the last two batches' quantisation (hid_scale, hid_y, hid_add and hid_sub, one half of each batch) given to VectorE, nothing else changed. Theory (GpSimd's operations beside VectorE's and the passing to and fro cost more than the operations themselves): although VectorE gets about 3 us of work more, the stretch from the last max to the third batch's silu shrinks to 22.5 to 24 us (23.4 to 25.1 before) and the one to the last rescale from 8.9 to 10.0 to 7.5 to 8.3, total 132.5 to 134. Rival, by the sum in the prediction (more work behind the last max is a cost): tail stretch 24.5 to 26.5 us, chain 9 us or more, total 135.5 or more.

134.27 us, ratio 1.0074 (1.0016 to 1.0132). The chain shrank to 8.4 us on five cores and took 9.4 to 9.7 on three; the tail, at 25.0, did not shrink. Its POOL was still busy for 15.1 us there, and DVE stood idle where the order of the list made it wait for PE:

```profile
113.31 0.42 DVE L351 TENSOR_TENSOR out_t<-bank,x 128x256 f32<-128x256 f32 x1 [1.45 <-PE bank L1412]
```

The theory fell in the tail: to move this work alone, in the old order, gains nothing. Eleven of DVE's instructions are still held there, by 4.4 us in all, and the 1.1 us less of that is eaten by some 1.3 of added work.

e14 undoes carried waits, idle transposes and the four operations together:

> The changed kernel with three parts undone together: all carried waits apart, no idle transposes behind the last mix, four operations of the third batch back on GpSimd. Theory (the parts add up: 1.2, 0.3 and 1.1 us in the tail by the single runs, 0.3, 1.1 and 0 in the chain): 20.6 to 21.1 us from the last max to the last silu, 8.4 to 8.9 from there to the last rescale, total 121 to 123 us. Rival (undone one at a time each is covered by the others, together they make up the whole gain of the tail): 23 us or more and total 124 us or more. Second rival (they share one cover): 20 us or less.

122.08 us (120.78 to 122.23), ratio 0.9078 (0.9002 to 0.9153). The tail takes 20.4 us (20.1 to 21.6) where the parts alone add up to 20.8, the chain 8.2: about additive, both a little below the theory's bounds, its total inside them. Three parts make up 2.2 of the 6.1 us of the tail.

## Why the prediction was wrong

**What bounds the kernel** was named rightly by stage: a head of dependent steps, a clock lost in batch 0, attention at ACT's pace, a tail of DVE's own. Term by term, from core 1 before to core 5 after:

**The head.** Forecast 1.3, within 3.1 (first exp at 18.5), measured 21.60 - 16.82 = 4.8. The normalisation was put at 8.3 to 9.3 and ended at 7.2, for it was neither held nor begun at 7.7. The price of the row of zeroings was seen, but the term then gave most of it back, by weight steps on DVE and ten idle transposes at up to half clock. They ran at full clock. Failed: the clock of the head was treated as a detail of the give-back; in e4 a fall there made 4.2 us out of a delay of 1.2.

**Batch 0.** Forecast 2.5, measured 20.7 - 23.5 = -2.8 on that core, -0.3 in the mean. This was the prediction's "25 at half, which gains nothing and loses up to 4": the clock did fall. Of its own signs, "the 35th exp starts before 38" missed (40.28), and the wrong sign "a clock of 0.50 for 8 us of batch 0" came. Here rival A was right.

**The rest of attention.** Forecast 1.0, up to 3.5; measured 49.4 - 45.8 = 3.6. The prediction's own sums for the stage were 44.9 for ACT and 45.9 for DVE, near the 45.8 that came; of the 3.5 us between 45.9 and before it gave 2.5 back because "handovers show". They did not: ACT's idle time went from 2.4 to 0.2 us, and its other work, put at 2.6, was 3.8 (5.4 before, by the lines). Mis-sized by 2.6.

**The tail up to silu(3).** Forecast 1.5, at most 4; measured 23.4 - 16.4 = 7.0. This is the step that failed most. Its sum of work was good: 17.2 us by starts, 18.2 measured. What was wrong is the sentence "With fewer POOL operations beside it I give 0.9 back". The same paragraph had 16.0 us of work in a stretch of 25.1, and left the other 9 us unpriced; the new list has one such microsecond. By the traces of the two kernels (above), instructions held beside POOL made up 5.5 us of the 9 and make up 0.6 now, and DVE's idle time went from 2.2 us to none: 7.1 us together, where the prediction gave 0.9 back for the one and nothing by name for the other. e9 shows that work on POOL alone does the holding, at 0.5 us of DVE's time for each operation. POOL was busy for 17.4 to 17.8 us of that stretch and is for 8.75; at e9's 2.5 us for 4.2 of POOL that makes 5 us, an estimate from those rows that agrees with the 4.9.

What stays open is which edits did it. e2, e3 and e7 measured 1.2, 0.3 and 1.1 alone, and 2.2 together (e14). The rest, nearly 4 of the 6.1 us in the mean, goes with the order of the lists as a whole and with the other moved work; e13 and e8 show that neither the moved work they tried nor idle transposes gain it in the old order.

**The last chain and the end.** Forecast 2.0 + 0.8, measured 2.8 + 0.6. Right in mechanism. The wait for the store was called 0 to 0.5 and costs 0.5 (e10); the last wait was expected at about 3 us and is one for that store:

```profile
112.39 0.49 DVE L939 TENSOR_TENSOR out_t<-banks,x 128x128 f32<-128x128 f32 x2 [1.60 <-DMA out<-out_t]
```

**Idle transposes, PE's waits.** Forecast 0; e3 says 2.1 in tail, chain and end together, most of it where the chain's and the end's terms had the clock. PE's waits alone: 0.2 on the path (e1). The prediction never priced the carried waits of the other engines: 1.5 us in tail and chain (e2).

**Around the span.** The 3.2 us belonged to two different executions. In every execution here whose cores are listed the time lies 1.5 to 2.2 us, once 2.8, above the slowest span.

Together: the span is 6.9 us shorter than forecast (head 3.5, rest of attention 2.6, tail 5.5, chain and end 0.6, less 5.3 for batch 0), and the median lies 1.3 us above it instead of 3.2: 8.8 us. Of the signs named beforehand, the normalisation's end (7.2), the clock in the tail's two stages (1.00 and 0.94, the latter with PE idle at the end) and the chain (7.2, under 8) came, but for that 0.94.

**The rivals:** A happened in batch 0 and not in the tail; B's late stacks are not in the trace; C's point of decision, 352-wide operations over 0.8, was not neared (at most 0.54 in the mean of a line); C and D are out. **The range** was too narrow for its own terms. Its lower end, 121, was called theirs, but their best cases (head 3.1, batch 0 4.7, the rest of attention 3.5, tail 4, chain 2.3, end 0.8) add up to 18.4 us, that is 116.5, below what was measured. Even so the bounds of the head and of the tail were passed singly (4.8 and 7.0), and the best case of batch 0 was missed by 7.5, so a range from that sum would have held by luck.

## What to carry to other kernels

Where the bounding engine's work sums to 16 us in a stretch of 25, price the 9 us between: list what each instruction takes alone and beside the other engine (VectorE beside GpSimd here), add the idle time, and take the sum as the bound of what a new order can give back. Here a pause of TensorE of 0.90 us went with 24 us at half clock; look for the pauses ahead of such a fall, fill those, and keep idle transposes out of stretches that already run at half clock. And compare stages of single cores, not totals: here the tail and the last chain repeat to hundredths of a microsecond where totals scatter by 2%.

## What was not expected of the hardware

- Each of five fillers on POOL held one DVE instruction, even a small one: 22 columns took 0.74 instead of 0.17 us (e9).
- A row of four zeroings on POOL held a waiting DVE instruction through all four on seven cores of eight (3.48 us instead of 0.34).
- Pauses of equal length (0.90 and 0.89 us) cost one core its clock and not another; pauses of 0.27 to 0.29 us preceded a fall in e6.
- TensorE stayed at 1.2 GHz for some 24 us although it was busy for 21.70 of the 23.46 us of batch 0.
- 51 of DVE's instructions in the tail carry a wait. With these and the other engines' waits apart the tail took 1.2 us more, so one carried wait is worth about 0.02 us, an estimate from e2.
- Stores of 128 KB took 2.6 to 3.3 instead of 1.8 us in e1, near a transfer of the instruction queue.
